# Ranks in three VectorE operations, v copied by ScalarE with its bias added later, eps added by GpSimd

## What was changed

The five operations of the ranks (greater, equal, equal times a table of earlier indices, their sum, and its reduction) become three: the difference, its comparison with a table that holds a tiny negative number for earlier indices, and the reduction. The copy of v from PSUM moves from VectorE to ScalarE in layers b and c, as it was in a, and loses the bias; the bias is added to the divided and transposed output as a per-partition bias of ScalarE's copy. The addition of eps to the variance moves from VectorE to GpSimd, as one more operation in front of the power. The slots stay.

```diff
             pool.memset(m.zero[:], 0.0).then_inc(cleared, 1)
+            pool.memset(m.eps[:], EPS).then_inc(cleared, 1)
...
-                pool.wait_ge(ready, b.counted(1, 1))
-                pool.tensor_tensor(rstd[:], var_eps[:], m.neg_half[:], ALU.pow).then_inc(done, 1)
-                pool.wait_ge(done, b.counted(3, 1))
+                pool.wait_ge(ready, b.counted(NT + 1, NT + 1))
+                pool.tensor_tensor(rstd[:], mean_var[:, 0:NT, 1], m.eps[:], ALU.add).then_inc(done, 1)
+                pool.wait_ge(done, b.counted(4, 1))
+                pool.tensor_tensor(rstd[:], rstd[:], m.neg_half[:], ALU.pow).then_inc(done, 1)
+                pool.wait_ge(done, b.counted(4, 2))
                 pool.tensor_tensor(shift[:], mean_var[:, 0:NT, 0], rstd[:], ALU.mult).then_inc(done, 1)
...
-                    if s == prep.at("copy_v") and prep.layer.hd == 4:
+                    if s == prep.at("copy_v"):
                         act.wait_ge(v_done, prep.counted(1, 1))
...
-                        act.activation(m.out_nt[0:HD, :], ps_small[0:HD, 1, :], ACT.Copy).then_inc(norm_copied, 1)
+                        act.activation(m.out_nt[0:HD, :], ps_small[0:HD, 1, :], ACT.Identity, bias=tail.layer.col[0:HD, 4:5]).then_inc(norm_copied, 1)
...
-                dve.wait_ge(s_aggr, b.counted(NT + 1, NT + 1))
-                dve.tensor_scalar(var_eps[:], mean_var[:, 0:NT, 1], EPS, None, ALU.add).then_inc(s_eps, 1)
...
-            RANKS = 5
+            RANKS = 3
...
-                    dve.tensor_tensor(m.greater[:], others, own, ALU.is_gt).then_inc(ranked, 1)
-                    dve.tensor_tensor(m.equal[:], others, own, ALU.is_equal).then_inc(ranked, 1)
+                    dve.tensor_tensor(m.greater[:], others, own, ALU.subtract).then_inc(ranked, 1)
                 if part == 1:
...
+                    dve.wait_ge(ranked, b.counted(RANKS, 1))
+                    ties = rt.table("ties").rearrange("p (e f) -> p e f", e=NE).unsqueeze(1).to_broadcast(shape)
+                    dve.tensor_tensor(m.greater[:], m.greater[:], ties, ALU.is_gt).then_inc(ranked, 1)
+                if part == 2:
                     dve.wait_ge(ranked, b.counted(RANKS, 2))
-                    before = rt.table("before").rearrange("p (e f) -> p e f", e=NE).unsqueeze(1).to_broadcast(shape)
-                    dve.tensor_tensor(m.equal[:], m.equal[:], before, ALU.mult).then_inc(ranked, 1)
+                    dve.tensor_reduce(m.rank[:], m.greater[:], AX.X, ALU.add).then_inc(ranked, 1)
                     dve.wait_ge(ranked, b.counted(RANKS, 3))
-                    dve.tensor_tensor(m.greater[:], m.greater[:], m.equal[:], ALU.add).then_inc(ranked, 1)
-                if part == 2:
-                    dve.wait_ge(ranked, b.counted(RANKS, 4))
-                    dve.tensor_reduce(m.rank[:], m.greater[:], AX.X, ALU.add).then_inc(ranked, 1)
-                    dve.wait_ge(ranked, b.counted(RANKS, 5))
...
-                    if s == prep.at("copy_v") and prep.layer.hd == 8:
-
-                        dve.wait_ge(v_done, prep.counted(1, 1))
-                        if positive(count := prep.counted(NWG, (1 - RING) * NWG)):
-                            dve.wait_ge(weighed, count)
-                        hd, HD = prep.layer.hd, prep.layer.HD
-                        src = ps_small[:, 0, 0:NT * HD].rearrange("p (t h d) -> p t h d", t=NT, h=H)
-                        bias = prep.layer.wide[:, 3:4, :].rearrange("p a (h d) -> p a h d", h=H).to_broadcast([P, NT, H, hd])
-                        dve.tensor_tensor(by_head(prep.layer.v_ones[:, prep.r])[:, :, :, 0:hd], src, bias, ALU.add).then_inc(v_copied, 1)
```

More of the change, by code:

```diff
@@ L189, in __init__ @@
         self.mean_var = sb("mean_var", [P, NT + 1, 2])
-        self.var_eps = sb("var_eps", [P, NT])
         self.rstd = sb("rstd", [P, NT])
@@ L193, in __init__ @@
         self.mean_var_in = sb("mean_var_in", [P, NT + 1, 2])
-        self.var_eps_in = sb("var_eps_in", [P, NT])
         self.rstd_in = sb("rstd_in", [P, NT])
@@ L202, in __init__ @@
         self.zero = sb("zero", [P, NT])
+        self.eps = sb("eps", [P, NT])
         self.shift = sb("shift", [P, NT])
@@ L211, in __init__ @@
             self.mean_var_rt = sb("mean_var_rt", [P, NT + 1, 2])
-            self.var_eps_rt = sb("var_eps_rt", [P, NT])
             self.rstd_rt = sb("rstd_rt", [P, NT])
@@ L216, in __init__ @@
             self.greater = sb("greater", [P, NT, NE, NE])
-            self.equal = sb("equal", [P, NT, NE, NE])
             self.rank = sb("rank", [P, NT, NE])
@@ L270, in place @@
         self.col = sb("col", [P, 8])
-        self.wide = sb("wide", [P, 4, D])
+        self.wide = sb("wide", [P, 3, D])
     def window(self, h):
@@ L327, in attention_stage @@
     MASKED_FROM = B * [layer.causal for layer in layers].index(True)
-    CLEARED = 3 if clear_blocks else 2
+    CLEARED = 4 if clear_blocks else 3
     def by_head(flat):
@@ L372, in attention_stage @@
         shifted, inv_done, divided, summed = sem("shifted"), sem("inv_done"), sem("divided"), sem("summed")
-        stats_done, aggr_done, eps_done, y_done = sem("stats_done"), sem("aggr_done"), sem("eps_done"), sem("y_done")
+        stats_done, aggr_done, y_done = sem("stats_done"), sem("aggr_done"), sem("y_done")
         v_cleared = [sem(f"v_cleared{n}") for n in range(NL)]
         rows_cleared = [sem(f"rows_cleared{n}") for n in range(NL)]
-        in_stats, in_aggr, in_eps, in_normed = sem("in_stats"), sem("in_aggr"), sem("in_eps"), sem("in_normed")
+        in_stats, in_aggr, in_normed = sem("in_stats"), sem("in_aggr"), sem("in_normed")
         bias_added, rstd_done, masked = sem("bias_added"), sem("rstd_done"), sem("masked")
@@ L385, in attention_stage @@
             scattered = [sem(f"scattered{r}") for r in range(RING)]
-            rt_stats, rt_aggr, rt_eps, rt_rstd, rt_normed = sem("rt_stats"), sem("rt_aggr"), sem("rt_eps"), sem("rt_rstd"), sem("rt_normed")
+            rt_stats, rt_aggr, rt_rstd, rt_normed = sem("rt_stats"), sem("rt_aggr"), sem("rt_rstd"), sem("rt_normed")
             rows_turned, rows_copied, scored, logits_read = sem("rows_turned"), sem("rows_copied"), sem("scored"), sem("logits_read")
@@ L514, in _, with scale_and_shift @@
             pool.wait_ge(loaded[0], LOADED[0])
-            def scale_and_shift(b, var_eps, mean_var, rstd, shift, ready, done):
-                pool.wait_ge(ready, b.counted(1, 1))
-                pool.tensor_tensor(rstd[:], var_eps[:], m.neg_half[:], ALU.pow).then_inc(done, 1)
-                pool.wait_ge(done, b.counted(3, 1))
+            def scale_and_shift(b, mean_var, rstd, shift, ready, done):
+                pool.wait_ge(ready, b.counted(NT + 1, NT + 1))
[3 more added lines that the diff above has]
+                pool.wait_ge(done, b.counted(4, 2))
                 pool.tensor_tensor(shift[:], mean_var[:, 0:NT, 0], rstd[:], ALU.mult).then_inc(done, 1)
-                pool.wait_ge(done, b.counted(3, 2))
+                pool.wait_ge(done, b.counted(4, 3))
                 pool.tensor_tensor(shift[:], m.zero[:], shift[:], ALU.subtract).then_inc(done, 1)
@@ L581, in step @@
                     if s == t.at("in_stats") and t.layer.norm_in:
-                        scale_and_shift(t.local(), m.var_eps_in, m.mean_var_in, m.rstd_in, m.shift_in, in_eps, in_rstd)
+                        scale_and_shift(t.local(), m.mean_var_in, m.rstd_in, m.shift_in, in_aggr, in_rstd)
                     if s == t.at("in_norm") and t.layer.norm_in:
@@ L596, in step @@
                     if mixing_of.there() and mixing_of.layer.combine and s == POOL_C["rstd"]:
-                        scale_and_shift(mixing_of.local(), m.var_eps_in, m.mean_var_in, m.rstd_in, m.shift_in, in_eps, in_rstd)
+                        scale_and_shift(mixing_of.local(), m.mean_var_in, m.rstd_in, m.shift_in, in_aggr, in_rstd)
                     if mx.there() and mx.layer.combine and s == POOL_C["residual"]:
@@ L603, in step @@
                     if rt1.there() and rt1.layer.route and s == ROUTE["stats"] + 1:
-                        scale_and_shift(rt1.local(), m.var_eps_rt, m.mean_var_rt, m.rstd_rt, m.shift_rt, rt_eps, rt_rstd)
+                        scale_and_shift(rt1.local(), m.mean_var_rt, m.rstd_rt, m.shift_rt, rt_aggr, rt_rstd)
                     if rt2.there() and rt2.layer.route and s == ROUTE["send"][0]:
@@ L613, in step @@
                     if s == tail.at("add_out") and tail.layer.norm_out:
-                        scale_and_shift(tail.local(), m.var_eps, m.mean_var, m.rstd, m.shift, eps_done, rstd_done)
+                        scale_and_shift(tail.local(), m.mean_var, m.rstd, m.shift, aggr_done, rstd_done)
             run_layers(pool, step, first, layers, sent)
@@ L858, in norm_apply @@
             def norm_apply(b, src, dst, rstd, shift, s_ready, s_done):
-                act.wait_ge(s_ready, b.counted(3, 3))
+                act.wait_ge(s_ready, b.counted(4, 4))
                 for tile in range(NT):
```

(24 more changed lines are left out.)

## The program it belongs to

```python
x = _layernorm(x + L0_attn(x))            # layer a: head size 4, not causal
nx = LN1(x); x1 = x + causal(nx)          # layer b: head size 8, q, k, v with a bias
nx2 = LN2(x1)                             # routing: 8 experts, top 2 of nx2 @ gate_W
moe = sum_e gate_e * (gelu(nx2 @ fc1[e].T + b1[e]) @ fc2[e].T + b2[e])   # e1
x = _layernorm(x + x1 + moe)
x = _layernorm(x + L1_attn(x))            # layer c: head size 8, causal, q, k, v with a bias
x = _layernorm(x + L1_ffn(x))             # e2: 16 experts, top 4, and a shared one

def attention(x):                         # of each layer
    v = x @ Wv + bv
    att = softmax(mask(q @ k.T) * scale)  # each row sums to 1
    return (att @ v) @ Wo + bo
```

## Baseline

| | before |
|---|---|
| time, median of 3 runs | 1578.09 us (1577.82 to 1579.33) |
| the profiled execution's own time | 1580.25 us |
| its span | 1578.5 us |
| PE, DVE, ACT, POOL busy, share of the span | 85%, 72%, 55%, 38% |
| layer b, 440 to 520 us: PE, DVE, ACT, POOL busy | 74.7, 63.6, 51.9, 58.0 us of 80 |
| layer c, 1000 to 1160 us: PE, DVE, ACT, POOL busy | 142.3, 121.4, 101.6, 111.5 us of 160 |
| eps addition on DVE, median of one | 0.17 us (0.24 us in the routing norm) |

### Its profile

The page is one execution under the profiler, slowest core; times in us unless marked ns, Lnnn a source line. Parts: engine busy times, 40 slices in busy tenths (PEclk is TensorE's granted clock), DMA queues, the critical chain, the costliest instruction groups (busy, mean ns, idle before and its releaser), DMA issues. The chain is left out here.

```text
span 1578.5 us, 31028 instructions
## 1 busy us (share of the span) xinstructions
PE 1344.0 (85%) x9441; PEld 978.0 (62%) x9441; DVE 1130.5 (72%) x2653; ACT 867.2 (55%) x1670; POOL 598.1 (38%) x1087
## 2 busy tenths in 40 slices
PE   4899999989999999459997388889998469999997
PEld 2677677667777676336775266666666346666665
DVE  3787788757887778359997277777776167777775
ACT  1677777666666665347775146666665243333332
POOL 5010111235777676734342656667754200000000
PEclk9999999999999999769999599999999579999999
DMA  6333341122222221134453422222211120000100
GB/s 211 121 95 98 101 128 34 41 48 48 60 60 60 60 54 45 40 107 134 140 152 92 115 53 56 60 62 62 53 41 25 48 93 1 21 21 22 32 14 13
DMA packets 113930, 107.27 MB, mean 68 GB/s; under 512 B 21328, under 2 KB 93328, under 8 KB 113552
## 3 DMA queue, kind: packets, MB, share of 16 engines
q1 hardware_dynamic: 105600, 89.89, 20.6%
q0 software_dynamic: 4672, 11.54, 2.4%
q10 hardware_dynamic: 3536, 4.34, 0.8%
HBM read 47.40 MB, written 37.36 MB: 54 GB/s over the span
## 5 line engine op out<-in xcount | busy, mean ns | idle before, releaser
L979 DVE TENSOR_REDUCE ab_neg_max<-ab_ps_max 128x2 f32<-128x512 f32 (+1 forms) x448 | 299.5, 687 | 96.1 <-PE ab_ps_max L678 60.8
L850 ACT ACTIVATE ab_probs<-ab_ps_exp 128x512 f32<-128x512 f32 (+1 forms) x512 | 271.3, 543 | 112.7 <-PE ab_ps_exp L658 56.3
L678 PE MATMUL ab_ps_max<-k_blocks,ab_q_stack 128*128 128x512 f32 x448 | 211.9, 475 | 24.4 <-DMA k_blocks<-ab_k_stack 16.6
L660 PE MATMUL ab_ps_exp<-ab_q_shift,k_blocks 128*128 128x256 f32 x768 | 204.6, 322 | 4.6 <-ACT ab_probs L850 4.5
L979 DVE TENSOR_REDUCE c_neg_max<-c_ps_max 128x2 f32<-128x512 f32 (+1 forms) x192 | 128.0, 687 | 57.0 <-PE c_ps_max L683 29.5
L1561 ACT ACTIVATE e_hidden<-e_ps_h 128x512 f32<-128x512 f32 (+1 forms) x104 | 62.0, 597 | 180.4 <-PE e_ps_h L1447 158.0
L660 PEld LDWEIGHTS ab_ps_exp<-ab_q_shift,k_blocks 128*128 128x128 f32 x768 | 144.4, 192 | 20.6 <-ACT ab_probs L850 7.0
L850 ACT ACTIVATE c_probs<-c_ps_exp 128x384 f32<-128x384 f32 x256 | 120.9, 487 | 64.1 <-PE c_ps_exp L658 59.9
L678 PEld LDWEIGHTS ab_ps_max<-k_blocks,ab_q_stack 128*128 128x128 f32 x448 | 85.5, 192 | 64.6 <-DVE ab_neg_max L979 38.9
L1424 POOL TENSOR_TENSOR e_rstd<-e_var_eps,e_neg_half 128x4 f32<-128x4 f32 x8 | 8.1, 1010 | 307.4 <-DVE e_var_eps L1640 307.4
L1475 PE MATMUL e_ps_y<-e_scaled,e_w_out 128*128 128x512 f32 (+1 forms) x208 | 107.4, 599 | 10.6 <-DVE e_scaled L1772 10.6
(11 more groups left out here) (338 smaller groups left out, 3520.3 us busy)
## 6 DMA issues: line engine op xcount, KB each, us to landing
routing_slots_x<-ab_zeros SPq DMA_DIRECT2D x64, 284.0 KB, 3.2
e_w_raw<-in_r_weights SPq DMA_DIRECT2D x23, 514.5 KB, 4.2
k_blocks<-ab_k_stack SPq DMA_DIRECT2D x64, 128.0 KB, 2.6
k_blocks<-c_k_stack SPq DMA_DIRECT2D x64, 128.0 KB
e_x_in<-routing_slots_x SPq DMA_DIRECT2D x23, 256.0 KB, 2.6
routing_slots_y<-e_y_rows SPq DMA_DIRECT2D x23, 256.0 KB, 2.0
k_blocks<-ab_k_stack SPq DMA_DIRECT2D x128, 32.0 KB, 2.0
after_stage<-ab_y_out SPq DMA_DIRECT2D x32, 128.0 KB
```

The lines of the kernel that those rows point to most:

```text
L660: ins = pe.matmul(bank[:, kt * S:kt * S + S], keys, m.q_shift[:, b.r, G, :], start=(kt == 0), stop=True, skip_group_check=True)
L678: ins = pe.matmul(bank, queries, blocks, start=True, stop=not causal, skip_group_check=True)
L850: act.activation(m.probs[:, h % (2 * WG), 0:b.layer.EW], ps_exp[:, h % 2, 0:b.layer.EW], ACT.Exp, scale=SCALE).then_inc(exp_done, 1)
L979: dve.tensor_reduce(m.neg_max[:, qt, GH * G + heads.start:GH * G + heads.stop], ps_max[:, n % 2, :].rearrange("p (h k) -> p h k", h=nh), A ...
```

## Expected

In layers b and c TensorE was taken to set the pace, with only small waits between its matmuls to win. Layer b's 6 us, layer c's 2 us and ScalarE's 1 us gave 1578 - 6 - 2 + 1 = 1571 us, range 1563 to 1580.

## Measured

The edit saved 1.3% of the run time.

The changed kernel took 1558.69 us (median of 4 runs, 1557.16 to 1561.32), beside 1578.71 us of the kernel before on the same chip: ratio 0.9874, 95% interval 0.9855 to 0.9892, or 20 us less. The profiled execution took 1557.20 us, with a span of 1555.5 us.

The account below looks back on a forecast made before the run.

Parts of the forecast that it names:

- TensorE sets the pace: Layers b and c: TensorE, busy 74.7 of 80 us and 142.3 of 160 us, leaves only small waits between matmuls to win.
- other waits would take their place: Layer b: of 12 us of TensorE waits over 16 turns only half, 6 us, comes back, though VectorE arrives earlier.
- 6 us were forecast: Layer b: expected gain, half of TensorE's waits of 0.75 us a turn, 12 us over 16 turns.
- priced at 2 us: Layer c: gain expected from VectorE shedding 0.43 us and two eps additions of 0.17 us a turn.
- most of each wait for the row maxima follows a fresh matmul: Layer c: reason for counting only 2 us although TensorE waits 8.3 us for row maxima in 160 us.
- the two cases weighed: Layer b's ranks: the new compare takes 0.28 us, saving 1.13 us of VectorE a turn, or 0.85 us, saving 0.56 us.
- the 1.13 us a turn: Layer b's ranks: VectorE saving if the new compare takes 0.28 us, given as 0.28 + 0.85 us.
- counted as 0.17 us: Layers b and c: VectorE time of one eps addition, which leaves for another engine in the norm's chain.
- ScalarE's part, priced at 1 us: Layer c: cost of ScalarE getting v's copy, about 0.37 us, while TensorE already waits for its probabilities; 1 us in all.
- the feared case of 1590 us: ScalarE's copy holds TensorE back 0.37 us in each of 32 turns, VectorE's relief only idle time; slower given 0.12.

## Review

### Why the prediction was wrong

The direction was right, and the size was not: 1571 us with a range of 1563 to 1580 us was forecast, a gain of 7 us, and 1558.69 us was measured, a gain of 20 us.

- **The main cause of the outcome.** In one half of each turn of layer b, and at one place in layer c, VectorE's program order sets the pace, and the change took operations out of just these places. In b VectorE works 8.68 us of each 20.60 us turn without a pause, and TensorE waits for the last operations of that run; the change cut the run to 7.51 us and the turn to 19.40 us. In eight kernels (before, changed, each part put back, two parts alone, ScalarE loaded) the turn less the run is 11.89 to 11.92 us: each us off the run is a us off the turn. From the first to the last turn b is 15.2 us shorter; with the ranks put back alone it lost 8.3 us of this, with eps put back alone 5.0 us, with v put back alone 0.4 us. In c, 0.53 us of v's copy and eps vanished in front of a reduction that TensorE waited for, and its wait fell from 0.94 to 0.37 us in one turn; c is 8.4 us shorter.
- **The step that failed: "TensorE sets the pace", because it was busy 74.7 of 80 us and 142.3 of 160 us,** and that only the waits put down to its matmuls (3.0 us in 80 us, 12 us in b) could be won, and only half of them, since other waits would take their place. No other wait took their place: neither of the two is listed any more, the wait for the outputs stayed at 0.4 us a turn, and TensorE's idle time fell from 1.35 to 0.67 us a turn of b. And more than waits could be won: the same matmuls at the same granted clock of 1.00 counted as busy for 19.23 us a turn before and for 18.74 us after. So layer b gave 15.2 us where 6 us were forecast, more than the 12 us of those waits. The waits of its weight loads, which the prediction did not count, fell from 5.2 to 1.1 us in 80 us, or by 1.0 us a turn, near to the 1.2 us by which the turn became shorter. The Trainium skill's page "Perfetto Trace Analysis", section "Identifying the Most-Contended Engine", says that the busy share of matmuls is no good measure of how near TensorE is to its limit; this trace agrees, by the 0.49 us of busy time a turn that went with the waits.
- **The mean hid the half turn.** VectorE was busy 63.6 of 80 us in b, 80%, and was taken for an engine with idle time. That idle time lay in the other part of the turn, where it waits for TensorE; in the part where the ranks stand there was none. So the forecast that half of TensorE's waits would stay, since others take their place, had no ground in the trace.
- **Layer c was priced at 2 us and gave 8.4 us.** The reason given, that most of each wait for the row maxima follows a fresh matmul, stood on no row. The timeline shows the opposite: at that place VectorE had been at the mixture, the statistics, eps and v's copy, and reached the reduction late. With v put back alone the layer lost 4.9 us, with eps put back alone 3.1 us, with the ranks put back 0.1 us. TensorE's wait for the row maxima, 8.3 us in eight turns before (the prediction took the stretch for nine turns), was 3.4 us after: 0.6 us a turn, where 2 us for the layer are 0.1 us a turn.
- **What was right, and what was only near.** The direction was right, and the new compare of the ranks takes 0.28 us, the short one of the two cases weighed. But the 1.13 us a turn that this case was to save on VectorE did not come: with the ranks put back alone VectorE's run was 8.23 us instead of 7.51 us, 0.72 us more, and with the ranks alone changed it was 0.61 us shorter than before. The 1.13 us counted a sum at 0.85 us that takes 0.29 us once eps has moved, and in the changed kernel the tally behind the ranks takes 0.38 us instead of 0.17 us. With the ranks put back alone the kernel took 1568.25 us beside 1581.25 us of the kernel before, ratio 0.9928 instead of 0.9874, all of it in b. The addition of eps, counted as 0.17 us, takes 0.24 us inside b's run; with it put back alone the run was 0.57 us longer, some 0.3 us by the addition with its handovers and 0.27 us by a tally that took 0.66 us instead of 0.38 us.
- **ScalarE's part, priced at 1 us, showed no cost,** and the feared case of 1590 us was far off: with one more copy of 0.41 us a turn on ScalarE behind v's copy the ratio was 0.9864 against 0.9874. What v's copy itself costs there was not separated from what its leaving VectorE gains. In b, v's copy gave nothing either (0.4 us when put back), for it stood where VectorE waited for TensorE anyway.

What stays open is why one turn at the start of b is 1.4 us longer in some kernels, the one before among them and the changed one not; it is 1.4 of b's 15.2 us. Open too is what happens at the end of b: the 15.2 us reach to the start of its last turn, but from the last output of layer a to the last output of b the change gave 12.5 us, and eps put back alone cost 2.8 us and not 5.0 us. The lengths of the layers and turns come from one profiled execution of each kernel.

### What to carry to other kernels

Lay the off-path engine's timeline over one turn and look for a stretch without idle time that ends in a handover: an engine that is 80% busy on average can be the one that sets the turn, and what was taken out of its unbroken run here, 1.17 of 8.68 us, came back in full, while the copy that stood behind the run was free. Judge TensorE's headroom by what its weight loads and matmuls wait for, not by its busy share: here 0.49 us a turn of the busy time went together with the waits. When a pair of engines trades work, place decides more than size: v's copy, 0.42 us off VectorE, was worth 0.33 us a turn in c and next to nothing in b.

### What the runs showed of the hardware that was not expected

**Small operations of VectorE stretch beside GpSimd.** The sum of the ranks, 128x128 with both inputs in SBUF, takes 0.29 us alone. Before the change it took 0.85 us in the median, and met GpSimd's residual addition:

```profile
489.53 0.73 POOL L612 TENSOR_TENSOR ab_x_res<-ab_x_res,b_wide 128x256 f32<-128x256 f32 x1
...
489.55 0.86 DVE L1024 TENSOR_TENSOR ab_greater<-ab_greater,ab_equal 128x128 f32<-128x128 f32 x1
```

It began 0.02 us after GpSimd's and ended 0.15 us after it (490.41 and 490.26 us), as if it only ran then. With the ranks put back alone, GpSimd's operation began after the sum had ended, and the sum took 0.29 us. The Trainium skill's page "SBUF — State Buffer", section "Who interferes with whom", says that a VectorE instruction with two inputs in SBUF contends with a GpSimd instruction that reads SBUF, over a pair of ports that only one of them can hold. This trace agrees for the residual addition, by the 0.86 and 0.29 us. It does not for GpSimd's power of 128x2: that took 0.72 us from 488.18 us on, and a compare of VectorE with both inputs in SBUF, from 488.44 us on, took 0.28 us all the same.

What was not foreseen is that such a collision moves. With eps alone on GpSimd the sum was short, and in 12 of 16 turns the tally of 0.17 us took some 0.60 us in its place, or the operation behind it 0.63 us. In the changed kernel, too, the tally takes 0.38 us in the median. So an operation's median in one kernel is no price for it in the next, and the 0.85 us of the sum were a property of its place.

**A bias from a column costs ScalarE 0.09 us.** The copy of the transposed output went from 379 ns to 470 ns in layer c when it took its bias from a column of 128 values, and with it the function Identity in place of Copy, which no run separates. The Trainium skill's page "ScalarE: Activation LUTs", section "What ACT_TABLE_LOAD costs", states about 93 ns for each such operand; the trace agrees. With v put back on VectorE and this copy plain again, layer b changed by 0.4 us; what the bias alone costs in time was not measured.
